# Another fixed order of interleaved steps on four engines of an eight-core transformer kernel

### What is the reference?

```python
x = x + _L0_attn_ref(_layernorm(x), ...)            # Mamba: conv, scan in chunks of 128, gate, MLP (704)
x = x + _L0_xattn_ref(_layernorm(x), ctx, pos, ...) # 32 heads of 8: softmax(rope(q) rope(k)^T / sqrt(8)) v
x = x + _L0_ffn_ref(_layernorm(x), ...)             # 8 low-rank experts, top 2
x = x + _L1_attn_ref(_layernorm(x), ...)            # mixture-of-memories attention, 8 heads
x = x + _L1_xattn_ref(_layernorm(x), ctx, ...)      # x @ attention^T, attention from ctx alone
x = x + _L1_ffn_ref(_layernorm(x), ...)             # 32 experts, top 8, and 2 shared

# _L1_xattn_ref: the "feature map" of the kernel is `attention`, which needs only ctx
query = teacher_features @ Wq.T + bq
key = teacher_features @ Wk.T + bk
attention = softmax(query @ key.T)
```

### What does the change do?

Only the four strings change. Every string keeps its length and the number of steps of each stream, and within a stream the steps keep their order.

```diff
 WEAVE = dict(
-    tensor=("302313323311111100002222211001021211100000130021231300000000301000000001100000110011110100000001"
-            "0011101001100011010000011001011111011011111101111111101111001010110000011111101111000011111"),
-    vector=("333333330131211001021201111020001110000011001321300000000000000000001011111111111111110111000101"
-            "00110000111111010111"),
-    scalar=("333233302331131110022210111200110000321330000310011010000000010000100000011011111101111111110011"
-            "010100011111011000011111"),
-    pool=("2222323133322212110000010011001101"))
+    tensor=("333312230103110110102222210011201211010000103032123100000000000031000000101001100001011101000000"
+            "0111001111100000110010100011001111011011111101111111101110100101010100011111111011000011111"),
+    vector=("332313333331010002112101111000021110000011002313100000000000000000010011111111111111111101000101"
+            "00010101101111110011"),
+    scalar=("330231333233103111022210110210110000321330000031011100000000001001000000100111111101111111011011"
+            "010010011111110001001111"),
+    pool=("2222103233332222111000010011001101"))
```

### What did one profiled run look like?

How to read it: one execution, slowest core, us unless ns; L and a number is a source line. 1 busy time by engine, 2 the same in 40 slices (tenths; PEclk the granted TensorE clock), 3 DMA queues, 4 the chain that set the end, 5 groups by cost and what they waited for, 6 DMA issues and landing times.

```text
span 254.6 us, 6074 instructions; the slowest of 8 cores (249.1 to 254.6 us)
## 1 busy us (share of the span) xinstructions
PE 230.5 (91%) x2291; PEld 180.7 (71%) x2291; DVE 172.9 (68%) x477; ACT 98.8 (39%) x228; POOL 72.1 (28%) x120
## 2 busy tenths in 40 slices
PE   6699999989968796999999998989899899999994
PEld 2487589989745474678789654657776489999993
DVE  2579764254699972423787586877977458997776
ACT  2434652321355673586222355644533022122220
POOL 2849998300372000001110423583530100000000
PEclk9869999999999997699999999999999999999999
DMA  6599900000000074000000004684874003960000
GB/s 160 179 284 276 322 20 3 0 4 0 0 0 3 2 221 178 1 4 3 0 3 1 0 3 126 234 298 120 294 273 158 0 0 87 296 239 3 1 4 21
DMA packets 6877, 24.31 MB, mean 95 GB/s; under 512 B 1344, under 2 KB 1600, under 8 KB 6336
## 3 DMA queue, kind: packets, MB, share of 16 engines
q1 hardware_dynamic: 6560, 22.43, 27.4%
q10 hardware_dynamic: 288, 1.49, 2.1%
HBM read 23.70 MB, written 0.13 MB: 94 GB/s over the span
## 4 chain that ended last, share of the span: by engine, by line
PE 73%; DVE 12%; issue 6%; ACT 4%; POOL 2%; DMA 1%; POOLq 0%; ACTq 0%; DVEq 0%
PE psum L810 69%; DVE area L1587 5%; PE psum L829 2%; DMA X<-in_x_dram 1%; DVE area L1747 1%; DVE H L1879 1%; ACT area L727 1%; PE psum L963 1%; POOL area L2070 1%; POOL small_work L1916 1%; PE psum L1077 1%; ACT AT L496 1%; DVE area L1571 1%; ACT AT L490 1%; DVE small_work L1363 0%
## 5 line engine op out<-in xcount | busy, mean ns | idle before, releaser
L810 PE MATMUL psum<-area 128*64 128x65 f32 (+7 forms) x1264 | 96.4, 266 | 4.6 <-issue 2.5
L810 PEld LDWEIGHTS psum<-area 128*64 128x64 f32 (+5 forms) x1264 | 79.9, 140 | 19.8 <-issue 8.8
L1916 POOL TENSOR_TENSOR small_work<-small_work,pw 128x1 f32<-128x1 f32 (+1 forms) x16 | 9.2, 577 | 92.9 <-DVE small_work L1365 85.0
L1587 DVE TENSOR_REDUCE area<-psum 128x2 f32<-128x512 f32 x32 | 20.1, 674 | 6.8 <-PE psum L810 6.8
L810 PE MATMUL psum<-identb 128*128 128x512 bf16 x69 | 20.7, 422 | 3.8 <-POOL identb L2139 2.0
L786 ACT ACTIVATE area<-psum 128x128 f32<-128x128 f32 x34 | 9.4, 277 | 33.4 <-PE psum L810 32.3
L637 ACT ACTIVATE area<-psum 128x512 f32<-128x512 f32 x32 | 17.9, 597 | 8.8 <-PE psum L810 8.7
L810 PE MATMUL psum<-AT,w_mamba 128*128 128x128 f32 x128 | 15.7, 279 | 1.1 <-ACT AT L496 1.0
L1879 DVE SCALAR_TENSOR_TENSOR H<-psum,area,H 128x256 f32<-128x256 f32 x32 | 15.5, 484 | 1.3 <-DVE area L1873 0.2
L810 PEld LDWEIGHTS psum<-AT,w_mamba 128*128 128x128 f32 x128 | 14.8, 192 | 2.0 <-ACT AT L496 1.4
L1747 DVE TENSOR_REDUCE area<-psum 128x2 f32<-128x512 f32 x24 | 15.0, 682 | 1.7 <-PE psum L810 1.7
(11 more groups left out here) (283 smaller groups left out, 373.1 us busy)
## 6 DMA issues: line engine op xcount, KB each, us to landing
area<-in_experts_dram SPq DMA_DIRECT2D x31, 384.0 KB, 4.5
w_mamba<-in_mamba_dram SPq DMA_DIRECT2D x1, 2816.0 KB, 15.2
w_mamba<-in_mom_dram SPq DMA_DIRECT2D x1, 2440.0 KB, 12.5
w_fexp<-in_fexp_dram SPq DMA_DIRECT2D x1, 2056.0 KB, 21.8
w_w_in<-in_w_in_dram ACTq DMA_DIRECT2D x1, 1288.0 KB, 8.6
w_w_in<-in_experts_dram SPq DMA_DIRECT2D x3, 384.0 KB, 5.0
w_ctx<-in_ctx_dram SPq DMA_DIRECT2D x1, 512.0 KB, 5.0
w_rot<-in_rot_dram SPq DMA_DIRECT2D x1, 512.0 KB, 16.1
```

Of the source, the lines that this page charges most:

```text
L810: return nc.tensor.matmul(out, lhsT, rhs, start=first, stop=last)
L1587: nc.vector.tensor_reduce(b.MX[:, i, h:h + 2], shaped(K.bank(("xs", i, g, p)), (2, T)), AX.X, ALU.max).then_inc(*K.step("vector", ("x_max" ...
L1916: nc.gpsimd.tensor_tensor(out, base, pw[:, 0:out.shape[-1]], ALU.pow).then_inc(*K.step("pool", name))
```

### What were the times without the change?

| | |
|---|---|
| median of 3 runs | 255.65 us (254.65 to 256.16) |
| profiled execution, its own time | 256.38 us |
| span of its slowest core (core 2) | 254.6 us |
| spans of the 8 cores | 249.1 to 254.6 us |
| mean granted TensorE clock of the cores | 0.966 to 0.993 |
| busy: TensorE / VectorE / ScalarE / GpSimd | 91% / 68% / 39% / 28% |

### What did the forecast say?

VectorE was taken as the limit from about 70 us, TensorE early with no slack. Two steps where the cross attention begins gave 255.65 - 0.4 - 0.8 = 254.4 us, range 251.5 to 257.2 us.

### Faster or slower?

The kernel now needs 1.1% less time.

The kernel with the new order takes 252.70 us (median of 9 executions, 251.25 to 254.40) against 255.38 us before (9 executions). The ratio is 0.9888, 95% interval 0.9859 to 0.9917: 1.1% faster. An execution of any kernel can be slower as a whole, with the clock of one die lowered (up to 285 us here); ratios and mean spans in this text leave such executions out. The spans of the eight cores in the profile are 246.2 to 249.9 us, where they were 249.1 to 254.6 us.

A forecast was written before the change was run, and what follows sets the result against it.

The forecast's parts named there:

- the larger of its two terms: Cross attention start: the feature map's reduce and negation fill VectorE's 1.03 us wait for tile 1's projection; 0.8 us.
- a wait of 0.46 us: Tile 0's first query projection waited for ScalarE's copy; tq now fills that, so the projection comes about 0.4 us sooner.
- my bad case: Alternating the two tiles makes one engine wait, TensorE starves and its clock drops a second time; about 258 us.
- Nothing to find: Convolution and scan: TensorE is busy all 10.00 us from 20 us, so another order finds nothing to fill; counted 0.
- The standstill and the half clock: From 96 to 102 us: TensorE's 2.49 us stand and 0.76 clock expected to stay; avoiding them gives some 3 us.
- The slower side: Whole kernel slower, chance 0.23; strongest way: the tile alternation starves TensorE and lowers its clock again, about 258 us.

### Why the direction was right and the forecast gain too small

The new order falls into three parts: the first part (convolution, scan and MLP of the Mamba block), the junction (nine TensorE steps, from the feature map's tq to its te, and five VectorE steps, where the cross attention begins), and the late part (everything behind: maxima and heads of both tiles, experts). The mean span is the mean of the eight cores over the timed executions; an undisturbed core is one with neither a standstill of over 0.5 us nor a lowered clock in the stretch. The forecast was 254.4 us, 1.2 us less than before, all of it from the junction. Measured were 252.70 us, 2.7 us less.

| new in the kernel | time ratio | mean span, us | shortest on a core, first key transposes to second attention, us |
|---|---|---|---|
| nothing | 1 | 251.4 | 113.08 |
| junction | 0.9973 | 251.4 | 112.37 |
| middle of the late part | 0.9971 | 250.4 | 111.55 |
| late part | 0.9956 | 249.5 | 110.89 |
| junction and late part | 0.9807 | 247.5 | 109.75 |
| all | 0.9888 | 248.2 | 109.78 |

**The main cause: the order of tile 0's heads and tile 1's maxima on TensorE, which the forecast left at zero, and the way in which it joins with the junction.** With only the late part in the new order the mean span of the cores fell by 1.9 us (251.4 to 249.5 us, time ratio 0.9956); with the junction too it fell by 3.8 us (ratio 0.9807, 0.9739 to 0.9875, from 4 executions); the whole change is at 0.9888. Its middle alone, 44 TensorE steps in which tile 0's heads and tile 1's maxima alternate, brings first to last maximum from 25.1 to 22.0 us on undisturbed cores, of which 1.5 us are left when tile 0 reaches its expert router. On such cores (last column) the late part gives 2.2 us, and the junction 1.1 us more where the late part is new.

**The forecast took the wrong engine for the limit.** It said that VectorE is the limit from about 70 us on, so that whatever lets it begin sooner moves the end, and read this from the stretch from 84 to 90 us, where VectorE is busy for 5.70 of 6.00 us. Just behind that stretch VectorE waited 1.40 and then 1.95 us for TensorE's scores in the kernel before, and in the new order it waits 0.95 and 0.35 us. This is the room that the forecast missed.

**At the junction the size was right, but the larger of its two terms came about in another way.** I had said that a feature map matmul would fill a wait of 0.46 us ahead of the first projection, worth 0.4 us. With the junction alone it measured 0.28 us (33.12 to 32.84 us from the first key transposes). I had said that the feature map's reduce and its negation would fill a 1.03 us wait of VectorE for TensorE, and took 0.8 us for it. First projection to first maximum did become 0.88 us shorter (9.88 to 9.00 us, on nearly every core), but that wait was not filled: VectorE now waits 0.96 us ahead of the reduce and 0.18 us ahead of the first maximum. What fell is its busy time in the stretch, from 7.88 to 6.83 us, most of it in the normalisation of the feature map. Core 2 before, then after:

```profile
74.10 1.54 DVE L1571 TENSOR_SCALAR area<-area,small_work 128x256 f32<-128x256 f32 x2
74.68 0.82 POOL L2010 CAST area<-area 128x768 bf16<-128x768 f32 x1
```

```profile
73.32 0.62 DVE L1571 TENSOR_SCALAR area<-area,small_work 128x256 f32<-128x256 f32 x2
...
74.48 0.67 POOL L2008 TENSOR_TENSOR area<-area 128x256 f32<-128x256 f32 x1 [1.55 <-DVE area L1547]
```

Before, GpSimd was at work beside the two instructions, and they took 0.67 and 0.96 us; now it is idle beside them, and they take 0.35 us each. They do so in all three kernels with the new junction and in none of the five without it. That GpSimd is the reason is read from this coincidence; no run moved its work alone, and not every instruction is slower beside it (each half of the rotation, L1537, takes 0.42 us with and without it). So the filling of the wait is a step that failed, and that its 0.8 us was nearly met was luck. Together the two terms are 1.16 us, against 1.2 forecast.

**The junction did not move the end by itself.** With the junction alone the time ratio was 0.9973 (0.9934 to 1.0012) and the mean span stayed at 251.4 us (to within 0.4 us). Part of the gain was given back in the next stretch: on the least disturbed core VectorE, sooner at its maxima, waited another 0.77 us for TensorE there, and first to last maximum grew by 0.4 us. That core still had 0.7 us of the gain at the second attention, so where all of it goes in the mean is not shown. With the new alternation behind it the junction is worth its 1.1 us on undisturbed cores, and it took another 2.0 us off the mean span (249.5 to 247.5 us). The sum added savings ahead of a stretch that has its own limit. The measured time lay in the forecast range because a term that I had left at zero came out as a gain, not because the sum was complete; and my bad case, about 258 us, lay outside that range.

**"Nothing to find" in the convolution and scan was wrong in sign.** TensorE is busy throughout there, which says that no idle time can be filled; it does not say that another order costs nothing. With only this part new, the time ratio was 1.0059 (1.0025 to 1.0094). First conv matmul to first key transposes takes 20.6 to 20.7 us with it and 20.2 to 20.4 us without, as the mean of the cores in eight kernels. Without this part of the change the kernel measured 250.74 us against 252.70 us with all of it; the intervals of the two ratios overlap, so that the part harms in the whole change is shown by its stretch, with which the mean span agrees (247.5 against 248.2 us), and not by the time.

**The standstill and the half clock were expected to stay.** In the kernel before TensorE stood for 2.49 us near 97 us, beside a large weight load, and then ran at half clock. The chance that this would go was priced at 3 us and left out of the sum. It is a good part of what separates the slowest core from the others. Before, core 2:

```profile
94.92 2.07 PE L810 MATMUL psum<-area 96*128 96x256 bf16 x33
99.48 1.06 PE L810 MATMUL psum<-area 128*32 128x128 f32 x11 [2.49 <-issue]
```

The change, core 5, where it is longest:

```profile
98.48 0.64 PE L810 MATMUL psum<-area 128*32 128x128 f32 x16 [0.27 <-ACT area L637]
100.38 1.05 PE L810 MATMUL psum<-area 98*128 98x128 bf16 x16 [1.25 <-issue]
```

Two things must be kept apart. The standstill has not gone; its longest is 1.25 us where it was 2.76 us. The half clock has gone from this stretch: before, six of eight cores had a granted clock below 0.95 in some stretch between 66 and 120 us. Over the six kernels that do not have both the junction and all of the late part it is 29 of 48 cores; over the two that have both it is 0 of 16. That is one execution of each kernel, but the mean granted clock over the cores of the timed executions agrees: 0.979 to 0.981 in the six, 0.985 and 0.984 in the two. A drop cost nothing on two cores with only the late part new (clock 0.86 from 66 to 78 us, first to last maximum still 21.97 us), and 1.6 us on a third (0.86 from 78 to 90 us, 23.56 us).

Why the clock holds when both are there is settled only in part. On 11 of the 40 cores without the new junction it fell between 72.7 and 74.4 us, within 2 us behind a wait of 1.70 us of TensorE for GpSimd; with the new junction this wait is 1.03 us, and on none of 24 cores did the clock fall there. Six drops at 99 to 102 us stand beside a standstill of 1.8 to 2.8 us, and the longest one in the two kernels is 1.25 us. The 13 drops from 76 to 88 us are not explained: TensorE's idle time from 66 to 90 us is 5.05 us with both and 5.5 us before on undisturbed cores, but with the middle of the late part alone it is 5.07 us as well, and five of eight cores lost the clock there.

**Moving the load was no substitute.** With the old order and the weight load issued some 12 us later, the ratio was 0.9987 (0.9946 to 1.0027): first to last maximum fell from 25.1 to 24.5 us, but standstills of up to 1.45 us came at 112 us. So the collision with the load is not the main thing that the change removes.

**The slower side.** I had named a second lowering of the clock. It came, elsewhere, on one core. Core 2 of the change waits for a row copy that runs beside the expert loads, and the next 48 matmuls take 2.87 us where the same 48 take 1.62 us at full clock:

```profile
184.05 0.60 PE L810 MATMUL psum<-area,onesb 1*128 1x512 bf16 x3 [1.64 <-DMA area<-area]
184.58 2.87 PE L810 MATMUL psum<-area 128*64 128x65 f32 x48
187.38 0.59 PE L829 MATMUL psum<-ident,area 128*128 128x128 f32 x3
187.90 1.62 PE L810 MATMUL psum<-area 128*64 128x65 f32 x48
```

That is 2.9 us together and makes this the slowest core, at 249.9 us beside 246.2 us for the fastest. Waits for these row copies of 0.3 to 1.6 us appear on some core of every kernel measured. So the median of the slowest core fell by 2.7 us and the mean span by 3.2 us (251.4 to 248.2 us); the stretches of the profiled executions alone, 3.9 us shorter on the mean core (239.6 to 235.7 us from the first conv matmul), show more than the executions keep.

### What carries over to other kernels?

Before adding up waits that an earlier start of one engine will fill, ask what bounds the stretch behind them: here 1.16 us ahead of it left the mean span as it was with the old order behind it, and, with a new one, it counted in full. When a forecast term comes out in the right size, look whether the wait that it was to fill is gone: here it stood, and the instructions beside it had become faster. When two tiles share an in-order engine, look at the consumer's waits in the alternation itself (VectorE's 1.40 and 1.95 us), not only where the engine is visibly idle. And where the metric is the slowest of eight cores, compare start times of the same steps on every core: one core's profile mixes what the order does with what hit that core.

### What did the runs show of the hardware?

TensorE's standstill lies inside a run of 16 like matmuls of one `weigh` step, in which the program has no wait: five ran, then 2.49 us passed, then the other eleven. A packet of the queue "q8 instruction", 0.02 MB, is in the trace of that core between 97.0 and 97.5 us, when the weight load kept the DMA engines busy:

```profile
DMA  0099009099900009099990000990000090090999
...
q1 hardware_dynamic: 21, 0.41, 95.3%
q8 instruction: 1, 0.02, 6.0%
```

(DMA of core 2 before, 97 to 98 us: share in 40 slices; then packets, MB and share of each queue.) With the load issued later the standstills came later. So I read them as instruction fetch held up by the load; only the coincidence is shown, and not for all: of the 31 standstills of over 0.4 us between 90 and 125 us in all kernels, 10 have no packet of an instruction queue in the trace of their core from 1.5 us ahead of them to their end. The Trainium skill, "Runtime: NRT & Kernel Launch", section "Instruction fetch mechanics", says that "the sequencer drives its own DMA queue to fetch the next page while executing the current one", in blocks of 16 KiB. The packet of 0.02 MB in the standstill agrees with it. The page calls the cost of a block's end mostly hidden; if the reading is right, up to 2.76 us of it showed here beside a large load.

The granted clock was also lost in the middle of ordinary work, where TensorE's longest visible wait was 1.7 us: 0.86 on average over 12 us from 66 or from 78 us, on some cores and not on others of the same execution. Means between 0.5 and 1.0 over a stretch contain times at the lower of two levels. The Trainium skill, "TensorE: Matmul & The Clock Gate", Part 1, lists the two states that one sees, 1.2 GHz and 2.4 GHz. The rows agree: two-microsecond windows of core 2 of the kernel before read 1.00, 0.78, 0.50, 0.50, 0.51 and 1.00 in turn from 96 us on.
